# A recommender kernel: pair rows converted ahead of the next block's evictions, the first block's look-ups and transpositions alternating, GpSimd making two of eight comparisons

## The chip, the cores and the metric

The kernel runs on one core of one Trainium2 chip. Times are microseconds on the device, from the first instruction to the end of the execution. TensorE does the matrix products, VectorE, ScalarE and GpSimd the element-wise work, SP issues most DMAs. In the profile they are PE (PEld for its weight loads), DVE, ACT, POOL and SP.

## The reference

For 1024 rows, 32 features each pick a row of 64 numbers from a table of their own. All 496 pair products of the picked rows join the 2048 picked numbers, and three dense layers follow.

```python
e = emb_tables[jnp.arange(F)[None, :], x]          # 1024 x 32 x 64
gram = jnp.einsum('bid,bjd->bij', e, e)
iu, ju = jnp.triu_indices(F, k=1)
cross = gram[:, iu, ju]                            # 496 products a row
h = jnp.concatenate([e.reshape(B, F * D), cross], axis=1)
h = jax.nn.relu(h @ W1 + b1)                       # 2544 -> 1024
h = jax.nn.relu(h @ W2 + b2)                       # 1024 -> 512
logits = h @ W3 + b3                               # 512 -> 1000
return jax.nn.sigmoid(logits)
```

## The kernel before

The 1024 rows are cut into four blocks of 256. Every product is made of three matmuls in fp32r: each operand is cut into a high part (ScalarE, a cast) and a low part (VectorE, original less high part).

A block has 16 tiles of picked numbers, two features each. Tiles 0 to 11 are **gathered**: GpSimd issues 48 indirect DMAs a block (line 434), and TensorE transposes two tiles at a time (`tr`, line 679), which ScalarE and VectorE evict (lines 461 to 464 and 560 to 564). The transposition m serves the tiles 2m and 2m+1. Tiles 12 to 15 are **looked up** (`look`, line 691): a table is multiplied by a one-hot matrix made by comparisons of the feature's ids with 1024 numbers, eight comparisons of 128 numbers for each feature (a half of a look-up, called h, two halves a look-up). They are made by VectorE (`ones`, line 623) and partly by GpSimd (line 405): `first_on_gpsimd(h)` says from which of the eight on. Before the change it is none in the first block and for the first two halves of a later block, and three of eight for the other six halves. Three halves fit in `hot`, so a comparison waits for an older look-up.

The order of the work is written out by hand in `schedule()`, and every engine walks the same list of items in order, each doing its own part. `emb`, `pair`, `l2`, `l3` and `look` are steps that use one 512 KB chunk of weights or tables. Their chunks are loaded by SP six steps ahead (into four raw buffers), converted by ScalarE (line 457, or 455 for tables) and VectorE (line 554, or 551) three steps ahead, as part of the item, into a ring of four. Both conversions come first in an item, ahead of what else it asks of the engine. ScalarE's conversion for a step waits until the step four before it has been used.

A block's **products** begin with `gram`: 256 small matmuls (line 710) give the pair products, ScalarE and VectorE copy the diagonal blocks into `dg`, SP writes it to DRAM and reads it back in another order into `gc` (`move`, eight transfers of 64 or 60 KB, line 379). Then `pairs` converts `gc` into `gchi` (ScalarE, line 485, which waits for the transfers) and `gclo` (VectorE, line 587), and four `pair` steps multiply them with the last rows of W1. In the same list stand the first look-up, the first transposition and the comparisons of the block after. `h1` then evicts layer 1, and the next block's tiles alternate with layers 2 and 3 of this one.

GpSimd has an order of its own: it walks the 192 gathers and puts comparisons between them by `gathers_before(h, c)`. Where two gathers have followed each other without a comparison, a small iota (`gap`, line 423) is put in and waited for. At the gather number `gathers_before_period(n)` it waits for the gram of block n-1 to end (line 416). So a block's period on GpSimd starts at the gram of the block before.

The items `pairs` and `pair` stand in `products()`, the first block's order in `first_block()`.

Of the kernel before, what the change touches and what calls it, by code (L numbers as in the profile page):

```python
# [12 lines left out]
GT = 2 * GP  # L13
LOOKS = KT - GT
SLOTS = GP + LOOKS
VC = 8
# [3 lines left out]
CROSS = 4  # L20
# [9 lines left out]
def schedule():  # L30

    def emb(n, *tiles):  # L40
        for k in tiles:
            yield ("emb", n, k)

    def l2(n, k):
        yield ("l2", n, k)
        if k % 2 == 1:
            yield ("h2", n, k // 2)

    def l3(n, k):
        if n >= 0:  # L50
            yield ("l3", n, k)
            yield ("out", n, k)

    def first_block():
        for k in range(LOOKS):
            yield ("ones", 0, 2 * k)
            yield ("ones", 0, 2 * k + 1)
            yield ("look", 0, GT + k)
            if k > 0:
                yield from emb(0, GT + k - 1)  # L60
        yield ("tr", 0, 0)
        yield from emb(0, GT + LOOKS - 1, 0)
        yield ("tr", 0, 1)
        yield from emb(0, 1)
        yield ("tr", 0, 2)
        yield from emb(0, 2)
        yield ("tr", 0, 3)
        yield from emb(0, 3)
        yield ("tr", 0, 4)
        yield from emb(0, 4)  # L70
        yield ("tr", 0, 5)
        yield from emb(0, 5)

    def later_block(n):
        yield from emb(n, 12, 0)
        yield ("ones", n, 4)
        yield ("look", n, 13)
        yield from emb(n, 1)
        yield from l2(n - 1, 0)
        yield ("tr", n, 1)  # L80
        yield ("ones", n, 5)
        yield from emb(n, 13)
        yield from l2(n - 1, 1)
        yield ("tr", n, 2)
        yield from emb(n, 2)
        yield ("ones", n, 6)
        yield from l2(n - 1, 2)
        yield ("look", n, 14)
        yield ("ones", n, 7)
        yield from emb(n, 3)  # L90
        yield from l2(n - 1, 3)
        yield ("tr", n, 3)
        yield from emb(n, 14)
        yield from l3(n - 1, 0)
        yield ("look", n, 15)
        yield from emb(n, 4)
        yield ("tr", n, 4)
        yield from l3(n - 1, 1)
        yield ("tr", n, 5)
        yield from emb(n, 15, 5)  # L100

    def products(n):
        more = n + 1 < BLOCKS
        yield ("gram", n)
        yield from emb(n, 6)
        if more:
            yield ("ones", n + 1, 0)
        yield from emb(n, 7)
        if more:
            yield ("ones", n + 1, 1)  # L110
        yield from emb(n, 8)
        yield ("move", n)
        yield from l3(n - 1, 2)
        if more:
            yield ("ones", n + 1, 2)
        yield from emb(n, 9, 10)
        if more:
            yield ("look", n + 1, 12)
        yield from emb(n, 11)
        if more:  # L120
            yield ("tr", n + 1, 0)
            yield ("ones", n + 1, 3)
        yield ("pairs", n)
        for k in range(CROSS):
            yield ("pair", n, k)
        yield ("h1", n)
        yield from l3(n - 1, 3)

    yield from first_block()
    for n in range(BLOCKS):  # L130
        if n > 0:
            yield from later_block(n)
        yield from products(n)
    for k in range(4):
        yield from l2(BLOCKS - 1, k)
    for k in range(4):
        yield from l3(BLOCKS - 1, k)


def first_on_gpsimd(h):  # L140

    return VC if h < 2 * LOOKS or h % (2 * LOOKS) < 2 else 5


def shared_before(h):

    return sum(first_on_gpsimd(i) < VC for i in range(h))


def gathers_before_period(n):  # L150

    return 4 * GT * n + 6 * (n - 1)


def gathers_before(h, c):

    n, at = divmod(h, 2 * LOOKS)
    ready = gathers_before_period(n) + {2: 4, 3: 12, 4: 18, 5: 25, 6: 31, 7: 36}[at] + 2 * (c - first_on_gpsimd(h))
    return min(BLOCKS * 4 * GT, ready)


def recsys_kernel(nc, x, xt, tables, w1, w2, b2, w3, b3, ident_in, out):
# [26 lines left out]
    with ctx:  # L189
# [201 lines left out]
        def _(pool):  # L391
# [6 lines left out]
            def compare(h, c):  # L398

                i, f = divmod(h, 2)  # L400
                if c == first_on_gpsimd(h):
                    pool.wait_ge(s_xb[i % 2], 16 * (i // 2 + 1))
                    if h >= HOTS:
                        pool.wait_ge(s_used, used_after(*LOOKED[(h - HOTS) // 2]))
                last = nc.gpsimd.tensor_scalar(hot[:, h % HOTS, c, :], xb[:, i % 2, f, :],  # L405
                                               vals[:, c:c + 1], None, ALU.is_equal)
                if c == VC - 1:
                    last.then_inc(s_hotp, 1)
# [4 lines left out]
            for g, (n, k, t, f) in enumerate(gathers):  # L413
                for period in range(1, BLOCKS):
                    if g == gathers_before_period(period):
                        pool.wait_ge(s_gram, GROUPS * period)
                while made < len(comparisons) and gathers_before(*comparisons[made]) <= g:
                    compare(*comparisons[made])
                    made += 1
                    close = 0  # L420
                if close == 2:
                    gaps += 1
                    nc.gpsimd.iota(gap[:], [[1, 256]], base=0, channel_multiplier=0).then_inc(s_gap, 1)  # L423
                    pool.wait_ge(s_gap, gaps)
                    close = 0
                close += 1
                m = k // 2
                if g == 0:
                    pool.wait_ge(s_idx, 1)
                if (n, k, t, f) == (1, 0, 0, 0):  # L430
                    pool.wait_ge(s_idx, 2)
                if n >= 2 and (k % 2, t, f) == (0, 0, 0):
                    pool.wait_ge(s_t, GP * (n - 2) + m + 1)
                nc.gpsimd.indirect_dma_start(  # L434
                    emb[:, n % 2, k, t, f * D:(f + 1) * D], None, tables,
                    bass.IndirectOffsetOnAxis(ap=idx[:, BT * n + t, 2 * k + f:2 * k + f + 1], axis=0),
                ).then_inc(s_emb[n % 2][m], 16)
# [396 lines left out]
```

## Time and profile before

| | us |
|---|---|
| median of 3 runs | 482.52 (480.84 to 483.15) |
| profiled execution | 480.86 |
| its span, first to last instruction | 479.1 |

| engine | busy us | share of the span |
|---|---|---|
| TensorE (PE) | 410.2 | 86% |
| VectorE (DVE) | 349.6 | 73% |
| GpSimd (POOL) | 286.2 | 60% |
| ScalarE (ACT) | 229.2 | 48% |

The profile is of one execution. A busy share is a mean over stages that have different limits, so the stages are looked at one by one: the first block up to its gram (0 to 83.86), from there one stretch from gram to gram for each of the blocks 1 to 3 (called block 1, 2 and 3 below; each begins with the products of the block before), and the tail from 408.45. A number in square brackets behind an instruction is the time that its engine stood idle before it, and what ended that.

### The profile page before, as it was taken

What the parts mean: (1) busy time and instruction counts of PE and PEld (TensorE: products, weight loads), DVE (VectorE), ACT (ScalarE), POOL (GpSimd) and SP (SyncE); (2) the same over time, 40 slices, a digit from 0 to 9 for tenths busy, and PEclk for the clock granted to TensorE, in tenths of its full rate; (3) what the DMA queues carried; (4) which work ended last, traced back from release to release, by engine and by line L of the source; (5) the groups of instructions that cost most, each with busy time, mean ns of one, the idle gap of its engine ahead of it and who ended that gap; (6) DMA issues with size and microseconds to landing.
All of it is one profiled execution on the core that took longest, in us unless ns stands there. A gap on an engine that the chain in (4) does not pass through costs nothing.

```text
span 479.1 us, 10091 instructions
## 1 busy us (share of the span) xinstructions
PE 410.2 (86%) x4064; PEld 403.5 (84%) x4064; DVE 349.6 (73%) x681; ACT 229.2 (48%) x350; POOL 286.2 (60%) x300
## 2 busy tenths in 40 slices
PE   0366898995899995995999999897799999899997
PEld 0266898894899995894999999797799999899996
DVE  4988777897478992798278997598468999744660
ACT  2322354543446563545255665446155567544542
POOL 6878883488868887388838888488846830000000
PEclk9997798997999997999799999799799999999999
DMA  7744464396456674397466678199367657396612
GB/s 234 230 96 146 121 190 144 110 277 205 143 176 184 196 256 143 124 282 254 108 207 208 189 200 284 58 279 295 106 204 229 171 181 260 113 297 202 188 44 88
DMA packets 39007, 88.89 MB, mean 186 GB/s; under 512 B 6512, under 2 KB 16944, under 8 KB 38448
## 3 DMA queue, kind: packets, MB, share of 16 engines
q1 hardware_dynamic: 32816, 81.94, 53.5%
q0 software_dynamic: 6144, 6.30, 7.2%
q8 instruction: 32, 0.52, 0.5%
q14 instruction: 15, 0.12, 0.1%
HBM read 79.83 MB, written 8.39 MB: 184 GB/s over the span
## 4 chain that ended last, share of the span: by engine, by line
PE 62%; POOL 19%; issue 7%; DVE 6%; DMA 2%; ACT 2%; ACTq 0%; DVEq 0%; POOLq 0%
POOL emb L434 15%; PE h1p L660 13%; PE h1p L661 13%; PE h1p L662 13%; PE misc L660 5%; PE misc L662 5%; PE misc L661 5%; PE misc L710 4%; PE misc L691 3%; POOL hot L405 2%; POOL gap L423 2%; DMA emb<-tables_dram,idx 2%; DVE wsplit L554 1%; PE misc L679 1%; DVE hot L623 1%
## 5 line engine op out<-in xcount | busy, mean ns | idle before, releaser
L434 POOL DMA_INDIRECT emb<-tables_dram,idx x192 | 207.5, 1081 | 52.4 <-issue 43.3
L554 DVE TENSOR_TENSOR wsplit<-wraw,wsplit 128x512 fp32r<-128x512 f32 x224 | 147.7, 704 | 56.1 <-ACT wsplit L457 53.6
L457 ACT CAST wsplit<-wraw 128x1024 fp32r<-128x1024 f32 x112 | 117.5, 1049 | 100.5 <-PE h1p L662 69.9
L660 PE MATMUL h1p<-xhi,wsplit 128*128 128x256 f32 x512 | 150.1, 293 | 1.5 <-DVE h1lo L607 1.5
L661 PE MATMUL h1p<-xlo,wsplit 128*128 128x256 f32 x512 | 147.8, 289 | 0.0
L662 PE MATMUL h1p<-xhi,wsplit 128*128 128x256 f32 x512 | 147.6, 288 | 0.2 <-issue 0.2
L660 PEld LDWEIGHTS h1p<-xhi,wsplit 128*128 128x128 f32 x512 | 101.7, 199 | 2.2 <-issue 2.0
L661 PEld LDWEIGHTS h1p<-xlo,wsplit 128*128 128x128 f32 x512 | 101.6, 198 | 0.0
L662 PEld LDWEIGHTS h1p<-xhi,wsplit 128*128 128x128 f32 x512 | 101.3, 198 | 0.0
L405 POOL TENSOR_SCALAR hot<-xb,vals 128x256 fp32r<-128x256 int32 x54 | 61.1, 1133 | 21.1 <-PE misc L691 19.4
L623 DVE TENSOR_SCALAR hot<-xb,vals 128x256 fp32r<-128x256 int32 x202 | 69.3, 411 | 2.6 <-DMA xb<-xt_dram 2.2
L691 PE MATMUL misc<-hot,wsplit 128*128 128x256 f32 x256 | 40.6, 316 | 29.3 <-DVE hot L623 16.8
L691 PEld LDWEIGHTS misc<-hot,wsplit 128*128 128x128 f32 x256 | 37.4, 221 | 31.0 <-issue 27.3
L660 PE MATMUL h1p<-gchi,wsplit 128*128 128x256 f32 x128 | 39.9, 311 | 18.4 <-DVE gclo L587 18.4
L660 PEld LDWEIGHTS h1p<-gchi,wsplit 128*128 128x128 f32 x128 | 27.8, 217 | 19.2 <-issue 19.2
L661 PE MATMUL h1p<-gclo,wsplit 128*128 128x256 f32 x128 | 39.3, 307 | 0.0
L662 PE MATMUL h1p<-gchi,wsplit 128*128 128x256 f32 x128 | 39.0, 305 | 0.0
L660 PE MATMUL misc<-h2hi,wsplit 128*128 128x256 f32 x128 | 36.6, 286 | 0.8 <-DVE h2lo L598 0.8
L660 PE MATMUL misc<-h1hi,wsplit 128*128 128x256 f32 x128 | 36.3, 284 | 1.0 <-issue 1.0
L661 PE MATMUL misc<-h1lo,wsplit 128*128 128x256 f32 x128 | 36.2, 283 | 0.0
L662 PE MATMUL misc<-h1hi,wsplit 128*128 128x256 f32 x128 | 36.2, 283 | 0.0
L661 PE MATMUL misc<-h2lo,wsplit 128*128 128x256 f32 x128 | 36.2, 283 | 0.0
(47 smaller groups left out, 583.2 us busy)
## 6 DMA issues: line engine op xcount, KB each, us to landing
wraw<-w_dram SPq DMA_DIRECT2D x112, 512.0 KB
wraw<-tables_dram SPq DMA_DIRECT2D x16, 512.0 KB
xb<-xt_dram SPq DMA_DIRECT2D x16, 256.0 KB
gram_scratch<-dg SPq DMA_DIRECT2D x4, 1024.0 KB
out_dram<-res SPq DMA_DIRECT2D x16, 256.0 KB
emb<-tables_dram,idx POOLq DMA_INDIRECT x192
gc<-gram_scratch SPq DMA_DIRECT2D x16, 64.0 KB
gc<-gram_scratch SPq DMA_DIRECT2D x16, 60.0 KB
```

Of the source, the lines that this page charges most:

```text
L405: last = nc.gpsimd.tensor_scalar(hot[:, h % HOTS, c, :], xb[:, i % 2, f, :], vals[:, c:c + 1], None, ALU.is_equal)
L423: nc.gpsimd.iota(gap[:], [[1, 256]], base=0, channel_multiplier=0).then_inc(s_gap, 1)
L434: nc.gpsimd.indirect_dma_start(emb[:, n % 2, k, t, f * D:(f + 1) * D], None, tables, bass.IndirectOffsetOnAxis(ap=idx[:, BT * n + t, 2 * k ...
L457: nc.scalar.copy(whi(u % RING, w), wraw[:, u % RAWS, 0:w]).then_inc(s_whi, 1)
L554: last = nc.vector.tensor_tensor(wlo(u % RING)[:, part], wraw[:, u % RAWS, part], whi(u % RING)[:, part].bitcast(fp32), ALU.subtract)
L623: last = nc.vector.tensor_scalar(hot[:, h % HOTS, c, :], xb[:, i % 2, f, :], vals[:, c:c + 1], None, ALU.is_equal)
L660: nc.tensor.matmul(dst, whi(slot)[:, cols], hi, start=start, stop=False, skip_group_check=True)
L661: nc.tensor.matmul(dst, whi(slot)[:, cols], lo, start=False, stop=False, skip_group_check=True)
L662: return nc.tensor.matmul(dst, wlo(slot)[:, cols], hi, start=False, stop=stop, skip_group_check=True)
L679: last = nc.tensor.transpose(misc[:, i % 2, NB * k + P * t:NB * k + P * (t + 1)], emb[:, n % 2, 2 * m + k, t, :], ident[:])
L691: last = nc.tensor.matmul(misc[:, i % 2, NB * f:NB * (f + 1)], wsplit[:, slot, P * (VC * f + c):P * (VC * f + c + 1)], hot[:, (2 * a + f) ...
L710: last = nc.tensor.matmul(misc[D * h:D * (h + 1), 2 * (g % 2) + t, D * q:D * (q + 1)], zq, zq, start=True, stop=True)
```

## The change

Three things are changed, all in the order of the work; no instruction computes anything else.

- In the first block a transposition and a gathered tile follow each look-up and its tile. Before, all four look-ups came first, and the transpositions after.
- In `products`, `pairs` stands in front of the next block's first look-up, and `pair` 0 in front of the comparisons `ones` 3. Before, both stood behind the look-up, the transposition and those comparisons.
- From the second block on, GpSimd makes the last two of eight comparisons for all eight halves of a block (16 a block). Before, it made three of eight for six halves (18). Its periods start 3 gathers earlier for each block (`gathers_before_period`: each period leaves 3 more gathers of the block after ahead of its wait, not 6), and the places of the comparisons among the gathers are new.

```diff
--- before.py
+++ after.py
@@ -56,16 +56,8 @@
             yield ("ones", 0, 2 * k)
             yield ("ones", 0, 2 * k + 1)
             yield ("look", 0, GT + k)
-            if k > 0:
-                yield from emb(0, GT + k - 1)
-        yield ("tr", 0, 0)
-        yield from emb(0, GT + LOOKS - 1, 0)
-        yield ("tr", 0, 1)
-        yield from emb(0, 1)
-        yield ("tr", 0, 2)
-        yield from emb(0, 2)
-        yield ("tr", 0, 3)
-        yield from emb(0, 3)
+            yield ("tr", 0, k)
+            yield from emb(0, GT + k, k)
         yield ("tr", 0, 4)
         yield from emb(0, 4)
         yield ("tr", 0, 5)
@@ -114,14 +106,16 @@
         if more:
             yield ("ones", n + 1, 2)
         yield from emb(n, 9, 10)
+        yield ("pairs", n)
         if more:
             yield ("look", n + 1, 12)
         yield from emb(n, 11)
         if more:
             yield ("tr", n + 1, 0)
+        yield ("pair", n, 0)
+        if more:
             yield ("ones", n + 1, 3)
-        yield ("pairs", n)
-        for k in range(CROSS):
+        for k in range(1, CROSS):
             yield ("pair", n, k)
         yield ("h1", n)
         yield from l3(n - 1, 3)
@@ -139,7 +133,7 @@
 
 def first_on_gpsimd(h):
 
-    return VC if h < 2 * LOOKS or h % (2 * LOOKS) < 2 else 5
+    return VC if h < 2 * LOOKS else 6
 
 
 def shared_before(h):
@@ -149,13 +143,13 @@
 
 def gathers_before_period(n):
 
-    return 4 * GT * n + 6 * (n - 1)
+    return 4 * GT * n + 3 * (n - 1)
 
 
 def gathers_before(h, c):
 
     n, at = divmod(h, 2 * LOOKS)
-    ready = gathers_before_period(n) + {2: 4, 3: 12, 4: 18, 5: 25, 6: 31, 7: 36}[at] + 2 * (c - first_on_gpsimd(h))
+    ready = gathers_before_period(n) + (0, 4, 9, 13, 20, 26, 31, 36)[at] + 2 * (c - first_on_gpsimd(h))
     return min(BLOCKS * 4 * GT, ready)
```

## Rows read from the trace of the kernel before

**Rows 1.** Windows by stage: length; busy PE, PEld, DVE, ACT, POOL; clock, DMA share, GB/s.
```profile
83.86:193.28 109.42, 94.26 (x969) 93.17 (x968) 83.26 (x161) 53.43 (x81) 83.02 (x82) 0.94 0.64 188
193.28:298.50 105.22, 98.46 (x1021) 97.77 (x1024) 84.29 (x163) 56.25 (x87) 78.35 (x77) 0.97 0.69 208
298.50:408.45 109.95, 102.06 (x1020) 100.30 (x1023) 86.49 (x167) 57.45 (x88) 65.44 (x63) 0.94 0.64 195
```

**Rows 2.** Waits of TensorE, whole run: waiting, awaited, us in total, times, longest.
```profile
PE h1p L660 <- DVE gclo L587: 18.4, 4, 5.9
```

**Rows 3.** Timeline of TensorE at the pair rows: start, us, line, tiles [idle before].
```profile
115.34 0.55 PE L660 MATMUL h1p<-gchi,wsplit 128*128 128x256 f32 x1 [5.95 <-DVE gclo L587]
...
120.64 0.28 PE L661 MATMUL h1p<-gclo,wsplit 128*128 128x256 f32 x1
120.76 0.28 PE L662 MATMUL h1p<-gchi,wsplit 128*128 128x256 f32 x1
...
435.68 0.36 PE L660 MATMUL h1p<-gchi,wsplit 128*128 128x256 f32 x1 [0.87 <-DVE gclo L587]
```

**Rows 4.** Timeline of VectorE ahead of the first pair rows.
```profile
102.45 4.17 DVE L554 TENSOR_TENSOR wsplit<-wraw,wsplit 128x512 fp32r<-128x512 f32 x6
107.26 0.43 DVE L570 CAST xlo<-misc 64x256 fp32r<-64x256 f32 x1 [0.64 <-issue]
...
109.34 1.33 DVE L554 TENSOR_TENSOR wsplit<-wraw,wsplit 128x512 fp32r<-128x512 f32 x2
110.71 0.69 DVE L560 TENSOR_TENSOR xlo<-misc,xhi 128x512 fp32r<-128x512 f32 x1
...
112.33 1.71 DVE L623 TENSOR_SCALAR hot<-xb,vals 128x256 fp32r<-128x256 int32 x5
113.96 1.23 DVE L587 TENSOR_TENSOR gclo<-gc,gchi 128x1024 fp32r<-128x1024 f32 x1
```

**Rows 5.** Timeline of ScalarE in the same stretch.
```profile
101.36 1.05 ACT L457 CAST wsplit<-wraw 128x1024 fp32r<-128x1024 f32 x1 [1.83 <-PE h1p L662]
...
110.70 1.04 ACT L485 CAST gchi<-gc 128x1024 fp32r<-128x1024 f32 x1
```

**Rows 6.** Timeline of TensorE at the last transpositions of blocks 1 and 2.
```profile
185.57 0.48 PE L679 MATMUL misc<-ident,emb 128*128 128x128 f32 x1 [6.71 <-DMA emb<-tables_dram,idx]
...
292.10 0.42 PE L679 MATMUL misc<-ident,emb 128*128 128x128 f32 x2
```

**Rows 7.** Timeline of the first block: VectorE, then TensorE's last transposition.
```profile
21.27 5.81 DVE L623 TENSOR_SCALAR hot<-xb,vals 128x256 fp32r<-128x256 int32 x16
...
33.70 5.37 DVE L623 TENSOR_SCALAR hot<-xb,vals 128x256 fp32r<-128x256 int32 x16
...
42.39 0.43 DVE L570 CAST xlo<-misc 64x256 fp32r<-64x256 f32 x1 [2.12 <-ACT xlo L472]
...
78.90 0.44 PE L679 MATMUL misc<-ident,emb 128*128 128x128 f32 x2 [2.04 <-DMA emb<-tables_dram,idx]
```

**Rows 8.** DMA packets by size, from 99.0 to 104.8 and from 104.8 to 108.0.
```profile
DMA packets 891, 1.31 MB, mean 226 GB/s; under 512 B 181, under 2 KB 677, under 8 KB 890
...
DMA packets 287, 0.91 MB, mean 283 GB/s; under 512 B 56, under 2 KB 56, under 8 KB 286
```

**Rows 9.** GpSimd by line, 89.32 to 181.74: busy, mean ns, idle before, releaser.
```profile
L434 POOL DMA_INDIRECT emb<-tables_dram,idx x48 | 52.0, 1083 | 12.1 <-issue 11.2 <-POOL gap L423 0.9
L405 POOL TENSOR_SCALAR hot<-xb,vals 128x256 fp32r<-128x256 int32 x18 | 21.8, 1210 | 4.0 <-PE misc L691 3.4
L423 POOL IOTA gap<- 128x256 int32 x7 | 2.5, 357 | 13.0 <-PE misc L710 12.9
```

**Rows 10.** GpSimd by line, 198.81 (its release) to 286.4.
```profile
L434 POOL DMA_INDIRECT emb<-tables_dram,idx x42 | 47.5, 1132 | 10.3 <-issue 9.4 <-POOL gap L423 0.8
L405 POOL TENSOR_SCALAR hot<-xb,vals 128x256 fp32r<-128x256 int32 x18 | 19.8, 1098 | 8.6 <-PE misc L691 8.0
```

**Rows 11.** Timeline of GpSimd: a comparison beside VectorE's.
```profile
113.94 2.03 POOL L405 TENSOR_SCALAR hot<-xb,vals 128x256 fp32r<-128x256 int32 x1
```

## Prediction

> **What bounds the kernel now.** I read the stages first, then TensorE's waits, then the engines around each wait. Cut at the start of each block's products (the gram), the run has a first block of 83.9 us, three blocks of 105 to 110 us, and a tail [rows 1]. In the three blocks TensorE is busy 94 to 102 us, so it sets the pace wherever nothing starves it. What starves it most is one wait, four times, 18.4 us in all: the first pair row's matmul waits for VectorE's low parts `gclo` [rows 2]. In the first of these TensorE is ready at 115.34 - 5.95 = 109.39 and stands 5.95 us [rows 3]. It then pays again: the 25 matmuls up to 120.64 take 5.30 us where 0.12 each, the spacing right after, would make 3.0, so 2.3 us more. The last block has only 0.87 us of it; the other two share 18.4 - 5.95 - 0.87, 5.8 each.
>
> Why so late? VectorE evicts the next block's look-up (from 107.26) and transposition (110.71), makes five comparisons (112.33), and only then subtracts `gclo` (113.96, 1.23 us) [rows 4]. ScalarE's half, `gchi`, runs at 110.70 behind its own evictions [rows 5]. The second bound is GpSimd: the last transposition of block 1 stands 6.71 us for gathered rows, that of the first block 2.04 us [rows 6, 7].
>
> **Pairs first.** In the new order the two conversions stand right behind the conversion of the weights of pair row 0: on ScalarE behind 101.36 + 1.05 = 102.4 [rows 5], on VectorE inside the run of six subtractions that starts at 102.45 [rows 4]. ScalarE now waits there for the pair values from DRAM, with the weights of pair row 1 and the look-up's eviction queued behind it; VectorE waits for `gchi` with the split of those weights and its half of the eviction behind. Have the values come? The eight transfers are 496 KB. The DMA view has 677 - 181 = 496 packets between 512 bytes and 2 KB in 99.0 to 104.8, and none in the next 3.2 us [rows 8], so they are down by about 104.8. Then `gchi` ends at 104.8 + 1.04 = 105.9 and `gclo` at 107.1, 2.3 us before TensorE's 109.39: the stall goes. ScalarE loses 2.4 us of waiting; the look-up's eviction comes at most a few us later, and its reader, the next block, is four pair rows (24 matmuls of 0.12, 2.9 us each) away. The weights of pair row 1 are converted and split by 105.9 + 1.05 + 1.3 = 108.3, needed at 112.3. The block's own comparisons (`ones` 3) slide behind pair row 0, and are read by a look-up much later. So TensorE gains 5.95 + 2.3 = 8.2 us in block 1 and 5.8 + 2.3 = 8.1 in blocks 2 and 3, and 0.9 in the tail, if nothing else is late. Next late is GpSimd.
>
> **GpSimd's share.** It makes 16 comparisons a block instead of 18, all eight halves taking part, four of them now at the very start of its period. VectorE makes six each, 48 in place of 46 a block; its price, 16 in 5.4 us or 0.34 each [rows 7], makes 0.7 us a block. I book this at nothing: VectorE has idle time in every block (83 to 86 us busy of 105 to 110 [rows 1]); without that cover it would cost 2 us over three blocks.
>
> Block 1. GpSimd's period runs from 89.32 to 181.74. In it 48 gathers take 52.0 + 12.1 (1.34 each with their issue), 18 comparisons 21.8 + 0.6 (1.24 each, the wait of 3.4 apart) and 7 spacer iotas 2.5 [rows 9]. Walking the new planner gives 48 gathers, 16 comparisons, 10 spacers: 64.1 + 19.9 + 3.6 = 87.6 against 89.0. The wait of 3.4 us was for a look-up of TensorE, which now comes 8 us earlier, so it goes too. The last rows come 1.4 + 3.4 = 4.8 us sooner, and with them the transposition that waited at 185.57 [rows 6]. TensorE would be there 8.2 us sooner still, so block 1 gains **4.8 us**, not 8.2; the rest turns into a longer wait at the same place.
>
> Block 2. Only three gathers (six before) are made ahead, so 45 remain where there were 42. At this block's prices, (47.5 + 10.3)/42 = 1.38, (19.8 + 0.6)/18 = 1.13 and 0.36 [rows 9, 10], 45 gathers, 16 comparisons and 9 spacers (4 before) make 61.9 + 18.1 + 3.2 = 83.2 us. GpSimd is released 198.81 - 193.28 = 5.5 us into the products and the rows landed 185.57 - 181.74 = 3.8 us after the last gather in block 1: 92.6 us in. TensorE comes to that transposition at 292.10 - 193.28 = 98.8 now [rows 1, 6], 90.7 without the stall. GpSimd binds by 1.9 us; the gain is 98.8 - 92.6 = 6.2. TensorE may then be slow for a while: after 2.04 us idle its matmuls ran slow, as they did after 5.95 [rows 3, 7]. I take 0.7 of at most 2.3 us for that: **5.5 us** (bounds 3.9 and 8.1).
>
> Block 3. 42 gathers, 16 comparisons, 7 spacers: 78.4 at the prices of block 2, 87.7 us in. TensorE's last transposition, put 6.4 us before the next products as in block 2, is at 110.0 - 6.4 - 8.1 = 95.5. Hidden: **8.1 us**. Tail **0.9 us**.
>
> The four early comparisons must be ready for the block's first look-up: six gathers and four comparisons at block 1's prices are 13.0 us from 89.32, 102.3; the look-up's weights come with the same steps as now, and TensorE reaches it at about 104 (109.39 less a transposition, 24 matmuls and the look-up). It is covered by 1.7 us; past that, in block 1, it would only eat into the wait for gathers. SP refills the index buffers behind these comparisons too, but comes to that only when the weights three steps past the look-up are split. Nothing else of SP's queue moves, apart from the first block's tables and weights alternating, 512 KB each.
>
> On the price of a GpSimd comparison the trace shows both ends: mean 1.21 and 1.10 us [rows 9, 10], and 2.03 us for the one at 113.94, while VectorE made its own comparisons and `gclo` [rows 4, 11]. The Trainium skill (SBUF — State Buffer, Who interferes with whom) says that the two engines share a port pair, that a VectorE comparison can take it, and that the loser blocks for the whole instruction; it speaks against putting four comparisons where VectorE makes its own, and the row at 113.94 agrees. By the means the sum is the one below; by the blocked price it would be that of the last rival.
>
> **First block.** Alternating puts a transposition's eviction and one more weight split between VectorE's comparisons. Now a cycle is: comparisons end (39.07), 3.3 us later the look-up's eviction starts (42.39) [rows 7]. I add: eviction 2.0 (107.26 to 109.34), the transposition's 1.6 (110.71 to 112.33 [rows 4]), one split 1.3: 8.2 after the comparisons. The second split waits until TensorE has finished the looked-up tile, which starts 3.8 after and takes 2.9 us at full or 5.1 at slow rate (0.21 a matmul [rows 3]), then 1.05 on ScalarE: the split ends 9.5 to 11.3 after, and 16 comparisons of 5.4 to 5.8 make a cycle of 15 to 17 us instead of 12.4. The first of these comparisons start at 21.27 now; with one eviction (1.6) and the two splits, the second behind a tile that starts at about 19.7, they start at 25.4 to 27.2 and end at 31.2 to 33 (27.1 now); two cycles on, the last end at 61.5 to 67; the last look-up and three more tiles put TensorE at the last transposition at 73 to 81.5. The gathers bind it at 78.90 [rows 7], and GpSimd's order there is unchanged. So the cost is **0**, covered by that wait; bounds -1.5 (the slow rate after the 2.04 us goes) and +2.5.
>
> **Sum.** 4.8 + 5.5 + 8.1 + 0.9 = 19.3 us. The profiled execution took 480.86 us (span 479.1): 461.6. The median of the runs is 482.52, 1.7 above it: **463.2 us**, which I predict.
>
> **Rivals.**
> - GpSimd does not bind block 2 and the first block gets its 1.5: the denser VectorE and fewer comparisons leave GpSimd quicker than its means. Gain 4.8 + 8.1 + 8.1 + 0.9 + 1.5 = 23.4, so 459. For: in block 3 gathers and comparisons are no dearer. Against: three gathers more.
> - GpSimd binds harder: the four early comparisons cost 2.03 each, 3.3 a block more. Blocks 1 and 2 lose 3.3 each, block 3 hides it: gain 12.7, so 470. For: [rows 11].
> - The first block is late by 2.5 or more: 466.
> - The change does not do what it says: the pair values land after 107.1, so `gclo` is as late as now, and ScalarE holds up the evictions besides. Block 1 keeps GpSimd's 4.8, the tail 0.9: 477. Against: 2.3 us of margin [rows 8].
> - Slower: GpSimd blocked by VectorE in all its comparisons. With x us more each, blocks 1 and 2 lose 16x each, block 3 16x less the 7.8 it has spare: the gain is gone from 48x = 27.1, x = 0.56, 1.8 us a comparison. At 2.03 (x = 0.82, 0.93 in block 2) blocks 1 to 3 lose 13.1, 14.9 and 7.1: 498.
>
> **How the numbers follow.** Forecast 0.48, quicker GpSimd 0.20, dearer early comparisons 0.13, late first block 0.08, late pair values 0.06, slower 0.05. The range takes the forecast with its bounds, the quicker case (459, less the 1.7 by which the profiled execution lies under the median: 457) and the dearer one with some of the first block's bound (472); what is left out is at most 0.2. About 0.5% (2.4 us) is what a measurement can tell from no change; every case but the last is faster by more: 0.93, same 0.02, slower 0.05.
>
> **What would show it.** Right: no wait of `h1p` for `gclo`, or under 1 us; matmuls of the pair rows at 0.12; a longer wait of block 1's last transposition for gathers (10 us, not 6.7) and one of about 2 us in block 2; no GpSimd wait for a look-up; the first gram at 82 to 86.5. Wrong: ScalarE waiting for the pair values past 107, the gram of the first block after 87, or GpSimd comparisons at 1.8 us.

## The result and the profile after

The changed kernel takes 464.57 us (median of 10 runs, 459.24 to 471.79) where the kernel before took 481.79 beside it: a ratio of **0.9609 [0.9566, 0.9653]**. Between the two medians it is 17 us less, or 0.964; the ratio leaves out, for both kernels, the runs that lie over 1.5% above the kernel's fastest. The prediction was 463.2, in a range of 457 to 472. The profiled execution of the change took 461.16 us with a span of 459.3, against 480.86 and 479.1. Lines from `products` on have numbers six lower than before.

The windows by stage of the change, cut at the grams again (length; busy PE, PEld, DVE, ACT, POOL; clock, DMA share, GB/s):

```profile
85.62:191.58 105.96, 94.28 (x968) 93.06 (x968) 85.05 (x165) 53.46 (x81) 77.49 (x79) 0.94 0.65 199
191.58:293.52 101.94, 97.22 (x1017) 96.60 (x1016) 86.71 (x167) 56.96 (x87) 78.29 (x79) 0.98 0.71 218
293.52:390.15 96.63, 95.54 (x1017) 95.10 (x1016) 86.32 (x167) 56.96 (x87) 67.60 (x65) 1.00 0.70 217
```

Against [rows 1], and with the first block and the tail:

| stage | before | after | measured | predicted |
|---|---|---|---|---|
| first block | 83.9 | 85.6 | +1.8 | 0 |
| block 1 | 109.4 | 106.0 | -3.5 | -4.8 |
| block 2 | 105.2 | 101.9 | -3.3 | -5.5 |
| block 3 | 110.0 | 96.6 | -13.3 | -8.1 |
| tail | 70.6 | 69.2 | -1.5 | -0.9 |

The sum is 19.8 us of span; the forecast said 19.3. That the totals agree so well is luck: one term that was too small (block 3) makes up for three that came out worse.

TensorE's waits, whole run (waiting, awaited, us in total, times, longest), the first lines of the view:

```profile
PE misc L685 <- DVE hot L617: 12.6, 7, 2.6
PE misc L673 <- DMA emb<-tables_dram,idx: 12.2, 4, 7.4
PE misc L685 <- DVE wsplit L545: 11.4, 1, 11.4
PE h1p L654 <- DVE xlo L564: 4.6, 4, 1.8
```

The 18.4 us behind `gclo` [rows 2] are gone altogether. The 4.6 us behind `xlo`, which the kernel before does not have, all lie in the first block, between its look-ups and their tiles. TensorE's timeline (start, us, line, tiles, and in brackets the idle before) shows what follows at the pair rows, at the last transpositions of blocks 1 and 2, and in the third gram:

```profile
112.29 0.66 PE L673 MATMUL misc<-ident,emb 128*128 128x128 f32 x4 [0.90 <-DMA emb<-tables_dram,idx]
112.70 0.36 PE L654 MATMUL h1p<-gchi,wsplit 128*128 128x256 f32 x1
112.90 0.28 PE L655 MATMUL h1p<-gclo,wsplit 128*128 128x256 f32 x1
113.02 0.28 PE L656 MATMUL h1p<-gchi,wsplit 128*128 128x256 f32 x1
...
183.13 1.11 PE L673 MATMUL misc<-ident,emb 128*128 128x128 f32 x4 [7.36 <-DMA emb<-tables_dram,idx]
...
285.70 0.66 PE L673 MATMUL misc<-ident,emb 128*128 128x128 f32 x4 [3.75 <-DMA emb<-tables_dram,idx]
...
293.52 2.10 PE L704 MATMUL misc<-z 64*64 64x64 f32 x128
296.37 0.80 PE L704 MATMUL misc<-z 64*64 64x64 f32 x36 [0.75 <-DVE dg L576]
297.50 1.61 PE L704 MATMUL misc<-z 64*64 64x64 f32 x92 [0.34 <-issue]
```

The first pair row starts without a wait and its matmuls come every 0.12 us; before, they stood 5.95 us and then came slowly [rows 3]. The wait moved to the gathers, as forecast: 7.36 us at block 1's last transposition (6.71 in [rows 6]) and 3.75 at block 2's, where there was none.

VectorE's and ScalarE's timelines at that place, and SP's, show how narrow it is:

```profile
104.40 2.48 DVE L548 TENSOR_TENSOR wsplit<-wraw,wsplit 128x512 fp32r<-128x512 f32 x4
110.52 1.23 DVE L581 TENSOR_TENSOR gclo<-gc,gchi 128x1024 fp32r<-128x1024 f32 x1 [3.63 <-ACT gchi L479]
```

```profile
109.44 1.05 ACT L479 CAST gchi<-gc 128x1024 fp32r<-128x1024 f32 x1 [4.58 <-DMA gc<-gram_scratch]
110.39 1.04 ACT L451 CAST wsplit<-wraw 128x1024 fp32r<-128x1024 f32 x1
```

```profile
100.18 4.13 SPq L373 DMA_DIRECT2D gc<-gram_scratch  x8
104.35 2.89 SPq L327 DMA_DIRECT2D wraw<-w_dram  x3
```

Both engines now wait for the pair values instead of working past them: ScalarE 4.58 us, VectorE 3.63 behind it. `gclo` ends at 111.75, TensorE comes to it at 112.70. The margin is 0.95 us, not 2.3.

GpSimd by line from 88 to 180 (busy, mean ns, idle before, releaser):

```profile
L428 POOL DMA_INDIRECT emb<-tables_dram,idx x49 | 54.3, 1107 | 12.4 <-issue 10.0 <-POOL gap L417 2.2 <-PE misc L656 0.3
L399 POOL TENSOR_SCALAR hot<-xb,vals 128x256 fp32r<-128x256 int32 x16 | 17.0, 1062 | 17.5 <-PE misc L704 16.9
L417 POOL IOTA gap<- 128x256 int32 x11 | 4.0, 362 | 0.1
```

A comparison costs 1.06 us (1.21 in [rows 9]), the wait for a look-up is gone, and ahead of this period GpSimd stands 16.9 us until the gram is over (12.9 in [rows 9]).

**What the prediction did not see** is in block 3. TensorE's timeline of the kernel before, in its third gram, and GpSimd's beside it:

```profile
298.42 0.69 PE L710 MATMUL misc<-z 64*64 64x64 f32 x13
299.50 0.35 PE L710 MATMUL misc<-z 64*64 64x64 f32 x5 [0.39 <-issue]
300.24 0.35 PE L710 MATMUL misc<-z 64*64 64x64 f32 x4 [0.39 <-issue]
...
304.74 4.78 PE L710 MATMUL misc<-z 64*64 64x64 f32 x193 [0.23 <-issue]
```

```profile
298.69 0.95 POOL L434 DMA_INDIRECT emb<-tables_dram,idx  x1 [0.27 <-issue]
299.94 1.39 POOL L434 DMA_INDIRECT emb<-tables_dram,idx  x1 [0.30 <-issue]
...
303.22 0.94 POOL L434 DMA_INDIRECT emb<-tables_dram,idx  x1 [0.31 <-issue]
309.61 0.34 POOL L423 IOTA gap<- 128x256 int32 x1 [5.45 <-PE misc L710]
```

This gram takes 11.1 us where the others take 5.4 to 6.1, and where the change's takes 5.6 (293.52 above). Four to six matmuls come (25 once), TensorE stands for "issue", and the rest runs off without a break from 304.74, 0.6 us after GpSimd's last gather ahead of its wait ended (304.16). In the change the last such gather ends at 289.7, before the gram. The difference is 5.5 us, and my reading of the profile had stopped at waits with a name. Not all of it is standing still. TensorE's busy time, clock, DMA share and GB/s in the two parts of this gram:

```profile
298.42:304.74 6.32, 4.10 (x65) 0.73 0.39 107
304.74:309.60 4.86, 4.86 (x194) 0.65 0.05 10
```

While the matmuls came in pieces, the granted clock fell to its lower level (1.2 GHz), and it stayed low for most of the rest: the last 193 took 4.78 us, 0.025 each, where in the change's third gram, at a clock of 1.00, 128 took 2.10, 0.016 each. So, as an estimate from these prices, up to 1.6 of the 5.5 us are the lower clock behind the last gather.

### The profile page after: what moved, and what is told of

It reads as the page before. It is cut to its first block, busy times and chain, and to the rows that moved or that the text cites. A ratio compares the mean times of both kernels' runs of the same rounds, so it can differ in the third digit from the quotient of the medians.

```text
span 459.3 us, 10099 instructions
## 1 busy us (share of the span) xinstructions
PE 406.3 (88%) x4064; PEld 399.5 (87%) x4064; DVE 352.8 (77%) x687; ACT 230.0 (50%) x350; POOL 281.1 (61%) x301
## 4 chain that ended last, share of the span: by engine, by line
PE 46%; POOL 22%; DVE 13%; issue 10%; DMA 5%; ACT 2%; SPq 1%; ACTq 0%; POOLq 0%; DVEq 0%
POOL emb L428 15%; PE h1p L654 10%; PE h1p L655 9%; PE h1p L656 9%; POOL hot L399 5%; DVE hot L617 5%; PE misc L654 4%; PE misc L656 4%; PE misc L655 4%; PE misc L685 3%; DVE wsplit L548 3%; PE misc L704 2%; DVE dg L576 2%; DMA emb<-tables_dram,idx 1%; DMA gram_scratch<-dg 1%
## 5 line engine op out<-in xcount | busy, mean ns | idle before, releaser
L548 DVE TENSOR_TENSOR wsplit<-wraw,wsplit 128x512 fp32r<-128x512 f32 x224 | 144.9, 694 | 37.8 <-ACT wsplit L451 33.4
L654 PE MATMUL h1p<-xhi,wsplit 128*128 128x256 f32 x512 | 153.1, 299 | 6.5 <-DVE xlo L564 4.6
L655 PE MATMUL h1p<-xlo,wsplit 128*128 128x256 f32 x512 | 150.7, 294 | 0.0
L656 PE MATMUL h1p<-xhi,wsplit 128*128 128x256 f32 x512 | 150.4, 294 | 0.0
L654 PEld LDWEIGHTS h1p<-xhi,wsplit 128*128 128x128 f32 x512 | 104.5, 204 | 8.7 <-issue 4.2
L655 PEld LDWEIGHTS h1p<-xlo,wsplit 128*128 128x128 f32 x512 | 104.4, 204 | 0.0
L656 PEld LDWEIGHTS h1p<-xhi,wsplit 128*128 128x128 f32 x512 | 104.3, 204 | 0.0
L399 POOL TENSOR_SCALAR hot<-xb,vals 128x256 fp32r<-128x256 int32 x48 | 53.4, 1112 | 42.4 <-PE misc L704 40.8
L617 DVE TENSOR_SCALAR hot<-xb,vals 128x256 fp32r<-128x256 int32 x208 | 75.5, 432 | 1.9 <-DMA xb<-xt_dram 1.7
L654 PE MATMUL misc<-h2hi,wsplit 128*128 128x256 f32 x128 | 36.6, 286 | 0.8 <-DVE h2lo L592 0.8
L654 PE MATMUL h1p<-gchi,wsplit 128*128 128x256 f32 x128 | 36.5, 285 | 0.0
L656 PE MATMUL h1p<-gchi,wsplit 128*128 128x256 f32 x128 | 36.2, 283 | 0.0
L655 PE MATMUL h1p<-gclo,wsplit 128*128 128x256 f32 x128 | 36.2, 283 | 0.0
L656 PE MATMUL misc<-h2hi,wsplit 128*128 128x256 f32 x128 | 36.2, 283 | 0.0
```

The costliest lines, as they stand in the source:

```text
L548: last = nc.vector.tensor_tensor(wlo(u % RING)[:, part], wraw[:, u % RAWS, part], whi(u % RING)[:, part].bitcast(fp32), ALU.subtract)
L617: last = nc.vector.tensor_scalar(hot[:, h % HOTS, c, :], xb[:, i % 2, f, :], vals[:, c:c + 1], None, ALU.is_equal)
L654: nc.tensor.matmul(dst, whi(slot)[:, cols], hi, start=start, stop=False, skip_group_check=True)
L655: nc.tensor.matmul(dst, whi(slot)[:, cols], lo, start=False, stop=False, skip_group_check=True)
L656: return nc.tensor.matmul(dst, wlo(slot)[:, cols], hi, start=False, stop=stop, skip_group_check=True)
```

## The experiments

All ratios are to the kernel before, run beside on the same chip. The same change gave 0.9609 in one set and 0.9535 in another (e9), so ratios of different sets can't be told apart to better than about 0.7%. Two theories stood against each other after the result. **Mine:** the pairs' order gives most of the gain, GpSimd's share takes what it can, and (from the first four runs on) gathers made during a gram starve TensorE. **The rival:** the third gram's stall has to do with where TensorE's instructions lie, and went by chance with the new order.

**The parts alone.** The diff above has three pieces: A (`pairs` and `pair` 0 earlier), B (the first block alternating), C (two of eight comparisons, periods and places). The short diffs are against the changed kernel where nothing else is said.

A alone, against the kernel before:

```diff
         yield from emb(n, 9, 10)
+        yield ("pairs", n)
...
+        yield ("pair", n, 0)
...
-        yield ("pairs", n)
-        for k in range(CROSS):
+        for k in range(1, CROSS):
```

> The pair rows first, and nothing else: first block and GpSimd's order as before. Theory (GpSimd binds): the gain is that of the pair rows alone, and the new split of the comparisons costs time in block 2, since it leaves 45 gathers there and not 42. First gram at 83.9 us; block 1 some 106 us (GpSimd's wait of 3.4 us for a look-up goes, its gathers still bind); block 2 some 97 us with no wait of its last transposition (42 gathers: 79.6 + 5.5 + 4 = 89 us in, TensorE there at 90.7); block 3 some 97; tail 69. Span 453, about 6 us under the changed kernel. Rival (the split of the comparisons carries part of the gain): without it VectorE and GpSimd are as late as before, blocks 2 and 3 stay at 101 us or more, and the run is no faster than the changed kernel, 463 us or more.

Measured: 0.9648 [0.9605, 0.9691]. The order of the pairs alone gives nearly all of the gain. The 453 us of span that I expected, 6 us under the change, were not reached (465.3): block 2 took 100.4 us and block 3 104.1, nearer to what I had given the rival. TensorE's waits hold two that I had not forecast:

```profile
PE misc L712 <- issue: 4.8, 9, 1.3
PE misc L693 <- POOL hot L407: 4.1, 2, 2.4
```

TensorE is earlier at the third gram, more gathers lie in it, and it takes 12.4 us. Its look-ups now wait for GpSimd's third comparison.

A and C, without B:

```diff
-            yield ("tr", 0, k)
-            yield from emb(0, GT + k, k)
+            if k > 0:
+                yield from emb(0, GT + k - 1)
+        yield ("tr", 0, 0)
+        yield from emb(0, GT + LOOKS - 1, 0)
...
```

> The changed kernel with the first block as before. Theory (alternating costs): the first gram comes at 83.9 us instead of 85.6, when the gathers allow it, the rest stays, so the run is 1.8 us shorter than the changed kernel. Rival (alternating is neutral or pays, as its transpositions free buffers earlier): first gram at 85.6 or later, the run as long or longer by some us.

Measured: 0.9593 [0.9544, 0.9643], the same as with B (0.9609, from another set). Alternating is worth nothing that can be told; e12 and e14 below say the same within one set.

B and C, without A:

```diff
-        yield ("pairs", n)
         if more:
             yield ("look", n + 1, 12)
...
+        yield ("pairs", n)
+        for k in range(CROSS):
```

> The changed kernel with the pair rows back behind the evictions. Theory (pair rows carry the gain): the wait for the low parts of the pair values is back at 5 to 6 us in three blocks. Block 1 is bound by the gathers, so it stays near 106; blocks 2 and 3 go to 104 to 105 us, tail 70; with 85.6 for the first block 472 us of span, a loss of 12 against the changed kernel. Rival (the split carries the gain): 465 us or less.

Measured: 0.997 [0.9919, 1.0021]. The wait is back, as it must be if A removed it:

```profile
PE h1p L652 <- DVE gclo L579: 20.5, 4, 6.8
```

The third gram is short here (6.1 us), and block 3 is 3.7 us shorter than in the kernel before. The first block (92.0 us), block 1 (112.1) and block 2 (106.3), each longer than there, take that back in this profile.

A and B, without C:

```diff
-    return VC if h < 2 * LOOKS else 6
+    return VC if h < 2 * LOOKS or h % (2 * LOOKS) < 2 else 5
...
-    return 4 * GT * n + 3 * (n - 1)
+    return 4 * GT * n + 6 * (n - 1)
```

> The changed kernel with the old split of the comparisons (three of eight on GpSimd for six halves, six gathers ahead). Theory (GpSimd binds): block 2 has 42 gathers left and no wait at its last transposition, some 97 us; first block 85.6, so about 4.5 us under the changed kernel and 1.8 over the one with the pair rows alone. Rival (the split pays, since it takes comparisons off GpSimd and evens them over the halves): slower than the changed kernel by some us, with waits of look-ups for GpSimd's comparisons.

Measured: 0.9634 [0.9583, 0.9684]. It stands like A alone, and not 4.5 us under the change as I expected: the third gram takes 12.3 us and look-ups wait 7.5 us for GpSimd.

**The third gram.** If gathers in it are the cause, they must do the same to another gram, whose instructions stand where they stood. Here 14 gathers of block 2, and not 3, are made ahead of its wait, so that they fall into the second gram; TensorE's program is the change's:

```diff
-    return 4 * GT * n + 3 * (n - 1)
+    return 4 * GT * n + (0, 0, 14, 6)[n]
```

> The changed kernel with 14 gathers of block 2 ahead of GpSimd's wait and not 3, so that it is still gathering while TensorE runs block 1's gram; TensorE's program is the same to the last instruction. Theory (the small matmuls of the gram starve for instructions while gathers are issued): this gram takes 11 to 12 us instead of 5.4, with idle pieces put down to issue, as the third gram did in all three kernels with the old split. Block 2's last transposition no longer waits for gathers (34 left). Rival (the stall of the third gram comes from where TensorE's instructions fall in its fetches, which the old split shifts): the second gram stays at 5.4 us.

Measured: 0.9577 [0.9485, 0.967]. TensorE's timeline in the second gram, and GpSimd's last gather:

```profile
197.58 0.97 PE L704 MATMUL misc<-z 64*64 64x64 f32 x29
199.66 0.34 PE L704 MATMUL misc<-z 64*64 64x64 f32 x4 [1.10 <-issue]
...
207.63 0.26 PE L704 MATMUL misc<-z 64*64 64x64 f32 x1 [0.25 <-issue]
208.34 5.85 PE L704 MATMUL misc<-z 64*64 64x64 f32 x198 [0.45 <-issue]
```

```profile
206.30 0.95 POOL L428 DMA_INDIRECT emb<-tables_dram,idx  x1 [0.30 <-issue]
214.32 0.94 POOL L399 TENSOR_SCALAR hot<-xb,vals 128x256 fp32r<-128x256 int32 x1 [7.08 <-PE misc L704]
```

The second gram took 16.6 us, not 5.4, and its last 198 matmuls ran off from 1.1 us after the last gather ended. The rival on the place of the instructions falls. The run's time does not tell it from the change (0.9535 beside it): the profile shows the cost in the gram, and block 2 as a whole is 108.4 us against 102.7, without a wait for gathers at its end.

The other way round: A alone (e1), but the third period starts 6 gathers ahead, not 12; against e1:

```diff
-    return 4 * GT * n + 6 * (n - 1)
+    return 4 * GT * n + 6 * (n > 1)
```

> The pair rows first with the old split, as in the first experiment, with 6 gathers ahead of each wait and not 12 ahead of the third. Theory (gathers in the gram starve it): the last gathers are made 9 us sooner, ahead of the third gram, which falls from 12.4 us to about 5.5; look-ups of blocks 1 and 2 still wait 2 us each for GpSimd's three comparisons. Blocks 1 and 2 as there, third gram and block 3 about 97 us instead of 104. Rival (the fall of TensorE's instructions): the third gram stays at 11 to 12 us, its program being the same.

Measured: 0.9614 [0.9535, 0.9694]; the third gram takes 5.6 us, not 12.4, and block 3 99.3, not 104.1. Look-ups still wait 5.8 us for GpSimd's third comparison. The same line in the kernel before, with nothing else changed:

> The kernel before, with one number changed: GpSimd's third period starts after 6 gathers made ahead, not 12, so none of block 3's gathers falls into the third gram. Theory (gathers made during a gram starve TensorE): the third gram takes 5.4 to 6 us where it took 11.1, the six gathers that come later (8.3 us at 1.38 each) are hidden in block 3, and the four waits for gclo stay (18 us): 5.5 us less, a ratio of 0.985 to 0.992. If the third gram's stall belonged to the order of the items, it stays at 11 to 12 us and the ratio is 1.00. If block 3 has no room for six gathers more, a wait of its last transposition takes the gain back: 1.00 with a gram of 5.5.

Measured: **0.9883 [0.9847, 0.9919]**, so 5.6 us less (0.0117 of 480.97), and its third gram is whole:

```profile
297.58 2.10 PE L710 MATMUL misc<-z 64*64 64x64 f32 x128
300.57 2.59 PE L710 MATMUL misc<-z 64*64 64x64 f32 x128 [0.89 <-DVE dg L582]
```

This is the price of the stall with what follows from it: one number in the planner, and nearly a third of the change's gain of 0.0391.

**Block 2's gathers.** If GpSimd binds block 2, more gathers made ahead must take the 3.75 us there, as long as they stay out of the gram. The change, with six ahead in periods 2 and 3:

```diff
-    return 4 * GT * n + 3 * (n - 1)
+    return 4 * GT * n + 6 * (n > 1)
```

> The changed kernel with 6 gathers ahead for blocks 2 and 3 (3 and 6 before). GpSimd stands 14 us ahead of the second gram, so 3 more gathers (1.45 each with spacers) are done long before it. Theory (gathers left bind block 2): 42 left instead of 45, the rows land about 4 us sooner, the wait of 3.75 at block 2's last transposition goes to about 0 and the slow matmuls behind it with it; the third gram stays at 5.5. Block 2 from 101.9 to 97 to 98 us, the run 4 us (0.8%) under the changed kernel. Rival (the wait moves elsewhere, to block 3 or into a gram): no change of the time.

The change itself, beside it:

> The changed kernel once more, on the chip of the next three, as what they are compared with. Every theory: some 0.961 of the kernel before.

Measured: 0.9392 [0.9327, 0.9457] for six ahead, 0.9535 [0.9452, 0.9618] for the change. Block 2 takes 97.6 us against 102.7, its last transposition has no wait, and no gram is longer than 6 us. The version with six ahead is well under the kernel before, and 1.5% under the change beside it, with intervals that just touch. Six ahead once more, and six ahead with the first block's old order as in e2:

> The change with six gathers ahead in periods 2 and 3 once more, beside the others of this call. If its first block of 93.4 us was that execution's own, this one has another length (85 to 93) at the same program; if it belongs to the program, it is 93 within 1 us again. Blocks 1 to 3 as before: 104, 97.6 and 96.8 us within 1 each. Ratio 0.933 to 0.946.

> The change with six gathers ahead in periods 2 and 3, but with the first block's old order. Theory (alternating is worth nothing that can be told): a ratio within 0.006 of the one with alternating, 0.933 to 0.945, the first gram anywhere between 83.9 and 91.1. Rival (the alternating order makes the first block longer, by the 85.6 to 93.4 us seen with it against 83.9 to 91.1 without): 2 to 5 us faster, 0.929 to 0.934. Other rival (it does help, as the slow idle stretches lie behind the look-ups): 0.946 or more.

Measured: 0.9486 [0.9426, 0.9545] with B, 0.949 [0.9441, 0.954] without: the same. Both lie above the ends that I gave (0.946 and 0.945); for the run without B that was the mark of a rival, that alternating helps, but the run with B moved as far. Block 2 is 98.1 us with B, with 1.38 us of wait at its last transposition, and 96.7 without B and without a wait. Against the change's 0.9535 and 0.9609, from other sets, they gain 0.5 to 1.3%, so that six ahead is faster than the change is likely and not beyond doubt; that it shortens block 2 shows in all three.

**The first block.** Its length is 82.1 to 91.1 us in six profiles of the old order and 85.6 to 93.4 in seven of the alternating one. So it does not tell the orders apart. Whether it belongs to the program (e8 and e14, one program, have 93.4 and 92.0; the change and e9, one program, 85.6 and 86.1) or to the execution (all five of 91 us and more, e2, e3, e7, e8 and e14, lasted longer than the median of their kernel's) is not settled. To see whether close gathers do to it what they do to a gram, I moved the spacers of six ahead: none among the first 24 gathers, one behind each of the other 24.

```diff
-                if close == 2:
+                if close >= (2 if g >= 48 else 1 if g >= 24 else 24):
```

> The change with six gathers ahead, and the spacers of the first block moved: none among its first 24 gathers, one behind every gather of the other 24 (before, one behind every second). Theory A (gathers that follow each other closely starve all engines of instructions in the first block as they starve the gram): the idle of TensorE and VectorE put down to issue between 45 and 75 us goes, the first gram starts at 83 to 87 and the ratio is 0.925 to 0.935; new idle may show before 30 us, where TensorE has little to do. Theory B (the length of the first block comes from something else, so spacing does nothing to it): the first gram lies between 85 and 93 as without it, ratio 0.935 to 0.945.

Measured: 0.9963 [0.9926, 1.0], the first block 107 us long. Both expectations fell, and the whole run is 20 us longer than e14 (medians 479.13 and 458.71). TensorE's, ScalarE's and VectorE's timelines, then GpSimd's:

```profile
26.75 0.27 PE L654 MATMUL h1p<-xhi,wsplit 128*128 128x256 f32 x1 [0.33 <-issue]
28.15 0.27 PE L655 MATMUL h1p<-xlo,wsplit 128*128 128x256 f32 x1 [1.13 <-issue]
...
30.95 0.37 PE L655 MATMUL h1p<-xlo,wsplit 128*128 128x256 f32 x1 [1.73 <-issue]
31.12 0.42 PE L656 MATMUL h1p<-xhi,wsplit 128*128 128x256 f32 x1
44.20 1.19 PE L685 MATMUL misc<-hot,wsplit 128*128 128x256 f32 x4 [12.66 <-issue]
```

```profile
38.75 1.04 ACT L451 CAST wsplit<-wraw 128x1024 fp32r<-128x1024 f32 x1 [18.28 <-remote]
```

```profile
39.83 1.36 DVE L548 TENSOR_TENSOR wsplit<-wraw,wsplit 128x512 fp32r<-128x512 f32 x2 [16.25 <-issue]
```

```profile
34.11 0.95 POOL L428 DMA_INDIRECT emb<-tables_dram,idx  x1 [0.30 <-issue]
35.07 0.36 POOL L417 IOTA gap<- 128x256 int32 x1
```

The gathers follow each other every 1.25 us from 5.5 us on; the first 20 us of that show little. From 26 us on TensorE gets one or two matmuls at a time, until at 31.5 its two tiles are done. ScalarE stands for 18.28 us before it converts the next weights. What this conversion waits for is old by then: the last packet of SP's queue ended at 27.1, and the 24 matmuls that free its place in the ring were over by 23.6 (in e14 it starts at 25.59). The first spacer comes at 35.07, and 3.7 us later ScalarE goes on. So it is not TensorE alone that is held up. VectorE's 16.25 us need no cause of their own: its subtraction uses ScalarE's conversion and starts as that ends (39.79). Nor does TensorE's wait from 31.5 on, for the comparisons behind that subtraction. The iotas put between gathers look like waste in the profile; without those of the first 24 gathers the first block is 15 us longer (106.95 against 92.0 in e14).

## Why the prediction was right, and where not

**The stall of the pair rows** went as forecast, in all four places, and e3 and e1 show that A alone takes it. The step that was out is its margin: the values came 23.8 us after the start of the gram (109.44 - 85.62), not 20.9 (104.8 - 83.86). SP issued them 1.1 us later (14.6 against 13.5 us after the gram's start), since the write of `dg` went out 0.95 us later and the first read now stood until that write had landed; and they needed longer, 9.3 us against 7.5. So the first sign of being wrong came true, ScalarE waiting past 107: 109.44, or 107.7 less the 1.8 us by which the gram came later. TensorE was 1.5 us late too (0.6 in the gram, 0.9 for gathered rows at 112.29). Without that it would have been ready at 109.39 + 1.76 = 111.15 and have waited some 0.6 us for `gclo`. The stall would have gone all the same; that no wait at all is left in block 1 is luck.

**Block 1**, -3.5 for -4.8. GpSimd's period itself was read well: 86.7 us (91.68 to 178.40) for 87.6. It began 0.6 us later, behind a longer gram; the rows landed 4.7 us after the last gather, not 3.8; and the way from there to the next gram took 8.45 us, not 7.7, because more of the 48 matmuls behind the idle ran at 0.21 us (18 against 10, at the lower clock). These three, 2.2 us, outweigh the 0.9. The sign of a wait of 10 us there missed: it was 7.36. TensorE came to it 90.2 us after the gram's start (183.13 - 7.36 - 85.62), 4.9 us sooner than before and not 8.2; as the gathers bind there, this cost nothing.

**Block 2**, -3.3 for -5.5. That GpSimd binds it was right, and the run with six ahead shows it. The term was mis-sized, and the wait is 3.75 us where about 2 was forecast: rows came 94.1 us into the block (285.70 - 191.58), not 92.6, and TensorE ran slow for longer behind that wait than the 0.7 that I gave it: 7.8 us to the next gram where 6.4 + 0.7 were booked.

**Block 3**, -13.3 for -8.1: **the step that failed** is "Hidden: 8.1 us". Without the gram's 5.5 us the rest is 7.8, so that step's own mechanism stands, but the stage held a second stall, which C removed by its smaller head start (e10 and e11 show that this line does it alone). The rows were there to be read: [rows 1] give block 3 a lower clock than block 2 (0.94 against 0.97) and 4.7 us more, and I took both for the pair rows, though block 2 has such pair rows too.

**The first block**, booked at 0 in bounds of -1.5 to +2.5, came out at +1.8. The cycle is 17.1 us, at the upper end of 15 to 17, and the last transposition comes at 81.95, just past the 81.5 that ended the range, and waits for no gather any more: the cover was used up. In other executions it is up to 93.4 us long, and the old order's up to 91.1. Close gathers can do this, as e13 shows with none between them; that they are the cause at the usual spacing was not shown.

**The tail**, -1.5 for -0.9, held the pair rows' wait and a shorter last gram.

**The rivals.** GpSimd not binding block 2: it binds, as the wait of 3.75 us shows. Late pair values (the change not doing what it says): the values did land past 107.1, as this rival asked, but `gclo` was not as late as before, so what it drew from that was wrong. A late first block: 1.8 us in this execution, under its 2.5. Dearer early comparisons: the four of block 1 took 0.94, 1.14, 1.04 and 0.95 us, so 2.03 [rows 11] was one case and no rule. The Trainium skill (SBUF — State Buffer, Who interferes with whom) says that VectorE's comparisons can take the shared ports, if their operands allow the mode that uses both, and that GpSimd then blocks for the whole instruction; here VectorE made six comparisons from 102.19 to 104.48, GpSimd's at 103.13 lay inside that, and it took 0.95 us: it was not blocked. The one of 2.03 us lay beside `gclo` as well as comparisons [rows 4, 11]; what made it slow no run shows. Slower, by comparisons at 1.8 us or more: not so, at a mean of 1.06.

## What to carry to other kernels

Idle that a profile puts down to "issue" in a run of many small matmuls has a cause too: look first at what GpSimd issues in the same microseconds, and keep indirect gathers out of such stretches. When one wait is removed, ask of each stage not only what is late next but also whether its length agrees with its neighbours': block 3 was 4.7 us longer than block 2 for no reason that I had named. A gain that agrees in total can hold a miss in every term, so compare stage by stage.

## What the runs showed of the hardware

While GpSimd issued gathers, mostly every 1.25 to 1.6 us, TensorE's small matmuls came in pieces: 256 of them took 11.1 us (the kernel before), 12.4 (e1) and 16.6 (e7), at a granted clock of 0.69, 0.72 and 0.60 over the gram, where the change's four grams took 5.4 to 6.0 at 1.00. Without spacers ScalarE was held up too, for at least 11 us beyond the landing of its weights, and VectorE behind it, though the DMA engines were hardly busy: from 31.5 to 38.7 us of e13 the gathers took 11% of their time, and nothing else moved. So it is not their bandwidth.

Gathers are not the only cause of such idle. The fourth gram of e9 took 8.7 us with GpSimd at rest since 379.3:

```profile
396.50 3.04 PE L704 MATMUL misc<-z 64*64 64x64 f32 x106 [2.21 <-issue]
```

What the engines lack then stays open. The Trainium skill (Runtime: NRT & Kernel Launch, Instruction fetch mechanics) says that each sequencer fetches its instructions in blocks through a DMA queue of its own, and that this is mostly hidden. The DMA view does show a late block: in the third gram of the kernel before a packet of the instruction queue comes between 302 and 303, some 4 us into the gram, and in e11, where no gather lies in it, between 298 and 299, at most 1.4 us in. In e9's fourth gram, too, it comes 3.3 us in (394.2). But TensorE ran freely only from 304.74, after the last gather, so the block's coming did not by itself release it. In the third gram of e1 the packet came at 292.9, 1.7 us in and hardly later than in the change (1.2), and the matmuls still came in pieces up to 298.31. So a late block does not explain it alone, and what else does no run tells.
